# GpSimd scales half of layer 1's expert weights in place of ScalarE, with a new order of steps

**Profile.** How to read it: one execution, slowest core, us unless ns; L and a number is a source line. 1 busy time by engine, 2 the same in 40 slices (tenths; PEclk the granted TensorE clock), 3 DMA queues, 4 the chain that set the end, 5 groups by cost and what they waited for, 6 DMA issues and landing times.

```text
span 243.6 us, 5005 instructions; the slowest of 8 cores (241.7 to 243.6 us)
## 1 busy us (share of the span) xinstructions
PE 228.5 (94%) x1645; PEld 178.4 (73%) x1645; DVE 195.9 (80%) x512; ACT 160.6 (66%) x391; POOL 143.0 (59%) x190
## 2 busy tenths in 40 slices
PE   8489999899999999999989998999998999999994
PEld 8478879766777886678757866687776777887873
DVE  0489599998998999664855686688995999999894
ACT  2102883385987689996899989866573665765650
POOL 4144503456566365724224653999999999999220
PEclk9959999999999999999999999999999999999999
DMA  5999999455778950000200000845002002002002
GB/s 179 258 289 316 374 332 287 169 182 174 225 262 214 308 205 2 3 0 3 88 1 0 4 0 5 200 130 190 1 1 86 3 0 86 1 0 89 0 0 86
DMA packets 7488, 28.95 MB, mean 119 GB/s; under 512 B 976, under 2 KB 1064, under 8 KB 5544
## 3 DMA queue, kind: packets, MB, share of 16 engines
q1 hardware_dynamic: 7464, 28.64, 37.2%
HBM read 26.51 MB, written 2.13 MB: 118 GB/s over the span
## 4 chain that ended last, share of the span: by engine, by line
PE 45%; DVE 18%; POOL 15%; DMA 7%; issue 7%; ACT 5%; SPq 1%; DVEq 0%; POOLq 0%; ACTq 0%
POOL h L689 9%; DMA table_sb<-table 7%; PE ps L736 5%; POOL stored_lo L693 5%; DVE bn L1131 4%; PE ps L831 4%; PE ps L715 4%; PE ps L739 4%; PE ps L718 4%; PE ps L737 4%; PE ps L716 3%; PE ps L844 2%; DVE x_pos L1215 2%; DVE stored_lo L1295 2%; PE ps L775 2%
## 5 line engine op out<-in xcount | busy, mean ns | idle before, releaser
L1131 DVE BATCH_NORM_STATS2 bn<-ring 128x6 f32<-128x256 f32 x128 | 44.3, 411 | 10.6 <-DMA ring<-x_pos 10.5
L689 POOL TENSOR_TENSOR h<-h,w_buf 128x512 f32<-128x512 f32 x36 | 49.9, 1411 | 2.8 <-ACT w_buf L1094 2.8
L682 POOL TENSOR_TENSOR h_lo<-h_raw,h_hi 128x512 fp32r<-128x512 f32 x18 | 23.2, 1291 | 28.6 <-ACT h_hi L1051 28.6
L1053 ACT ACTIVATE h_hi<-ps 128x512 fp32r<-128x512 f32 x46 | 27.4, 600 | 13.0 <-PE ps L739 11.4
L1290 DVE SCALAR_TENSOR_TENSOR h_lo<-ps,h_hi 128x512 fp32r<-128x512 f32 x46 | 31.1, 683 | 4.5 <-ACT h_hi L1053 4.2
L693 POOL TENSOR_TENSOR stored_lo<-h,stored_hi 128x512 fp32r<-128x512 f32 x18 | 25.7, 1433 | 7.4 <-ACT stored_hi L1070 7.4
L736 PE MATMUL ps<-h_hi,w_hi 128*128 128x512 f32 x64 | 28.1, 439 | 0.5 <-ACT h L1063 0.5
L1063 ACT ACTIVATE h<-ps,prm 128x512 f32<-128x512 f32 x36 | 24.4, 687 | 5.3 <-PE ps L739 4.9
L1070 ACT ACTIVATE stored_hi<-h 128x512 fp32r<-128x512 f32 x36 | 22.4, 632 | 8.3 <-POOL h L689 6.2
L944 PE MATMUL ps<-zeros 128*128 128x128 f32 x170 | 26.3, 311 | 1.0 <-POOL zeros L634 1.0
L715 PE MATMUL ps<-xn_hi,w_hi 128*128 128x512 f32 x64 | 26.9, 420 | 0.2
(11 more groups left out here) (155 smaller groups left out, 501.8 us busy)
## 6 DMA issues: line engine op xcount, KB each, us to landing
ring<-x_pos SPq DMA_DIRECT2D x15, 1024.0 KB, 7.3
w_buf<-route_rows SPq DMA_DIRECT2D x12, 256.0 KB, 10.1
x<-x_chan SPq DMA_DIRECT2D x4, 512.0 KB, 10.9
x_own<-x_own_in SPq DMA_DIRECT2D x4, 512.0 KB, 11.4
out<-x SPq DMA_DIRECT2D x8, 256.0 KB, 2.1
ring<-x_pos SPq DMA_DIRECT2D x2, 512.0 KB, 14.8
w_T_sb<-w_T SPq DMA_DIRECT2D x2, 512.0 KB, 15.8
wqk_sb<-wqk_T SPq DMA_DIRECT2D x1, 512.0 KB, 17.9
```

The costliest lines, as they stand in the source:

```text
L689: pool.tensor_tensor(h2[a][:], h2[a][:], w_buf[:, e, columns(j)], ALU.mult).then_inc(stored_weighed, 1)
L1131: op = dve.bn_stats(bn6[:, n % 2, h], chunk_view(k)[:, h].rearrange("p c j -> p (c j)"))
```

**Timings so far.**

| what | value |
|---|---|
| time, median of 3 runs | 246.12 us (246.01 to 246.19) |
| profiled execution: time | 245.38 us |
| profiled execution: span of the slowest core | 243.6 us |
| busy: PE, DVE, ACT, POOL | 228.5, 195.9, 160.6, 143.0 us |
| PE busy from 20 to 40 us | 19.14 of 20 us |
| PE busy from 60 to 80 us | 20.00 of 20 us |
| PE busy from 140 to 160 us | 18.41 of 20 us |
| POOL busy from 160 to 190 us | 30.00 of 30 us |
| granted TensorE clock from 20 us on | 1.00 |
| ACT scales layer 1, first and second half | at 27.70 and 31.27 us |
| POOL scales layer 2, both halves | at 28.78 us, 2.04 us in all |
| POOL idle after that | 8.35 us, until 39.17 us |
| ACT takes the first exponentials | at 33.19 us, after a wait for DVE |

**Task.**

```
x = x + conv_ref(layernorm_over_channels(x))     # attention over channels, gated
t = tokens(x)
h = relu(bn1(layernorm(t) @ W1[e] + b1[e]))      # for each of E = 8 experts
h = relu(bn2(h @ W2[e] + b2[e]))
y = h @ Wo[e] + bo[e]
t = t + sum_e y * softmax(mean(layernorm(t)) @ Wr + br)[e]
bn(h, g, b, m, v) = g * (h - m) * rsqrt(v + 1e-3) + b
```

**Patch.** A new step `scale_rest` on GpSimd scales the weights of experts 4 to 7 of layer 1, with one `tensor_scalar` (multiply, add) for each expert, between the folding of the parameters and the scaling of layer 2. ScalarE's second `scale_weights` step is gone. The second transpose step of layer 1 waits for the new semaphore. All four engines get a new `PLAN`; "busy" has 94 entries, where it had 85.

```diff
+    "scale_weights": (8,),
-    "scale_weights": (8, 11),
+    "scale_rest": (5,),
-    "scale_second": (5, 6),
+    "scale_second": (6, 7),
...
+                    if s == "scale_rest":
+                        pool.wait_ge(prm_ready, 1)
+                        pool.wait_ge(w_T_loaded[W1], 16)
+                        for e in range(E // 2, E):
+                            op = pool.tensor_scalar(w_T[W1][:, e], w_T[W1][:, e], scale_all[:, e:e + 1],
+                                                    tmp_all[:, e:e + 1], ALU.mult, ALU.add)
+                        op.then_inc(w1_rest_scaled, 1)
...
-                        pe.wait_ge((w_scaled, w2_scaled)[b], half + 1)
+                        pe.wait_ge(((w_scaled, w1_rest_scaled)[half], w2_scaled)[b], 1 if b == W1 else half + 1)
```

More of the change, by code:

```diff
@@ L79 @@
     "busy": (0, 1, 2, 3, 4, 5, 6, 7, 8, 9, 10, 11, 12, 13, 14, 15, 16, 17, 18, 19, 20, 21, 22, 23, 24, 26, 27, 28, 29,
[L80 to L94, removed]
[3 rows of a table removed]
-    "logits": (110, 167, 203, 227),
[3 rows of a table removed]
-    "logits_T": (116, 170, 204, 229),
-    "route_T": (235,),
-    "route_parts": (237, 238),
@@ L105 @@
[L105 to L125, removed]
@@ L126 @@
-    "norm_t": (52, 72, 115, 145, 164),
-    "xn_low": (55, 77, 124, 126, 149, 150, 169, 173),
[4 rows of a table removed]
[L132 to L139, removed]
@@ L140 @@
-    "low2": (None,) * 36 + (180, 181, 187, 189, 192, 197, 201, 202, 213, 214, 217, 223, 225, 229, 234, 235, 241, 244,
-        247, 252, 260, 261, 266, 270, 272, 275, 279, 280),
-    "add_experts": (210, 211, 230, 231, 255, 256, 281, 282),
[3 rows of a table added]
+    "sum": (25, 36, 48, 49, 51, 89, 103, 123, 128, 135, 138, 145, 152, 168, 175, 177, 184),
+    "wr_mean": (41,),
+    "proj": (56, 131, 155, 195),
+    "key_rows": (57, 139, 178, 211),
+    "weights_T": (59, 60, 64, 66),
+    "scores": (62, 134, 163, 199),
@@ new lines @@
+    "se1": (83, 144, 183, 215),
+    "se2": (87, 147, 185, 217),
+    "attn_T": (93, 151, 189, 221),
+    "values": (96, 97, 154, 158, 191, 193, 223, 224),
+    "x1_T": (100, 112, 159, 162, 194, 196, 226, 229),
+    "xn_T": (111, 125, 169, 170, 202, 203, 237, 238),
[3 rows of a table added]
+    "logits": (119, 173, 206, 232),
[3 rows of a table added]
+    "logits_T": (122, 176, 208, 235),
+    "route_T": (241,),
+    "route_parts": (243, 245),
+    "spread": (249, 254, 255, 258),
+    "layer3_stored": (257, 262, 265, 266, 273, 275, 283, 284, 285, 287, 288, 289, 292, 294, 302, 305, 306, 308, 310,
+        311, 312, 316, 319, 322, 325, 329, 333, 345, 356, 358, 359, 362, 363, 364, 366, 367),
@@ new lines @@
+    "layer3": (None,) * 36 + (260, 263, 267, 269, 278, 279, 293, 295, 296, 297, 299, 303, 315, 326, 331, 336, 337,
+        338, 341, 342, 348, 351, 352, 354, 361, 368, 369, 370),
+    "stats": (0, 1, 2, 3, 5, 6, 7, 8, 10, 11, 12, 13, 14, 16, 18, 19, 26, 27, 29, 34, 41, 43, 44, 45, 47, 49, 50, 52,
+        53, 57, 59, 62, 63, 65, 68, 69, 70, 72, 73, 76, 79, 81, 82, 83, 87, 88, 89, 90, 97, 99, 100, 102, 104, 107,
+        110, 111, 114, 116, 119, 120, 126, 127, 128, 129),
+    "var": (4, 9, 15, 17, 20, 36, 48, 56, 64, 75, 78, 86, 94, 103, 115, 121, 132),
@@ new lines @@
+    "newton": (21, 24),
+    "wr_centre": (22,),
+    "prm_var": (23,),
+    "centre": (25, 74, 105, 138),
+    "k_copy": (28, 80, 109, 143),
+    "low_weights": (30, 31, 37, 39),
+    "top": (32, 33, 84, 85, 122, 123, 145, 146),
+    "gate_sum": (35, 38, 92, 93, 133, 134, 152, 153),
+    "se_in": (40, 95, 135, 154),
+    "se_relu": (42, 96, 136, 156),
+    "gate": (46, 101, 139, 157),
+    "x1": (51, 55, 108, 112, 141, 142, 159, 160),
+    "norm_t": (54, 60, 117, 144, 163),
+    "xn_low": (58, 71, 124, 125, 148, 149, 169, 170),
[4 rows of a table added]
@@ new lines @@
+    "logits_add": (67, 130, 151, 165),
+    "low_bo": (162,),
+    "route_shift": (166,),
+    "route_share": (167,),
+    "route_low": (171, 174),
+    "weigh": (None,) * 36 + (177, 178, 182, 184, 190, 192, 196, 200, 203, 212, 213, 217, 222, 225, 232, 237, 238, 243,
+        245, 252, 255, 256, 260, 264, 268, 273, 276, 279),
+    "low2": (None,) * 36 + (179, 181, 185, 187, 193, 197, 199, 202, 205, 214, 215, 218, 223, 227, 235, 240, 242, 247,
+        251, 253, 257, 259, 263, 267, 270, 275, 278, 281),
@@ L143 @@
+    "stored_low_odd": (180, 183, 189, 195, 204, 206, 209, 216, 221, 224, 230, 234, 241, 248, 249, 271, 274, 277),
+    "add_experts": (208, 210, 228, 229, 262, 266, 280, 282),
     "column": (0,),
-    "root": (1, 2, 3, 4, 5, 17, 20, 27, 33, 37, 46, 47, 54, 63, 66, 81, 88),
+    "root": (1, 2, 3, 4, 5, 16, 19, 25, 32, 39, 41, 47, 53, 60, 73, 76, 85),
     "prm_root": (6,),
     "w1_sum": (7,),
-    "scale_weights": (8, 11),
-    "q_copy": (9, 43, 69, 104),
-    "high_weights": (10, 13, 14, 16),
@@ new lines @@
+    "q_copy": (9, 40, 63, 99),
+    "high_weights": (10, 11, 12, 15),
+    "exp": (13, 14, 44, 48, 82, 84, 111, 115),
+    "se_exp": (17, 55, 90, 120),
+    "attn_T_copy": (18, 58, 93, 124),
+    "x1_copy": (20, 24, 66, 69, 97, 101, 130, 133),
+    "root_t": (21, 26, 70, 100, 134),
+    "xn_rest": (22, 33, 74, 104, 138),
+    "xn_copy": (23, 34, 77, 78, 106, 107, 143, 145),
[3 rows of a table added]
+    "logits_copy": (29, 81, 110, 137),
+    "relu2": (30, 35, 38, 42, 45, 49, 51, 54, 57, 62, 64, 67, 71, 75, 80, 86, 88, 91, 95, 98, 102, 105, 112, 113, 116,
+        119, 121, 126, 127, 131, 135, 141, 146, 148, 151, 155),
@@ new lines @@
+    "high_wo": (123,),
+    "high_bo": (128,),
+    "route_exp": (140,),
+    "route_copy": (144,),
+    "route_high": (149, 154),
+    "spread_copy": (153, 159, 160, 161),
+    "stored_high": (157, 163, 165, 166, 170, 172, 174, 177, 179, 185, 186, 188, 189, 190, 192, 195, 196, 200, 201,
+        203, 205, 207, 209, 210, 214, 215, 218, 220, 224, 225, 233, 240, 242, 243, 245, 246),
+    "high2": (None,) * 36 + (162, 164, 168, 171, 175, 178, 181, 183, 187, 193, 194, 197, 202, 206, 212, 217, 219, 223,
+        227, 228, 230, 232, 235, 237, 239, 244, 247, 248),
@@ L174 @@
+    "pick": (0, 1, 2, None, None, 8, 9, 11, 14, 16, 17, 19, 21, 23, 27, 28, 30),
     "params": (3,),
     "params_w1": (4,),
-    "scale_second": (5, 6),
-    "xn_first": (9, 14, 26, 34, 41),
-    "low1_pool": (11, 13, 16, 19, 21, 22, 25, 27, 29, 31, 32, 33, 35, 36, 37, 39, 40, 42),
+    "scale_rest": (5,),
+    "scale_second": (6, 7),
+    "xn_first": (10, 12, 26, 34, 41),
+    "low1_pool": (13, 15, 18, 20, 22, 24, 25, 29, 31, 32, 33, 35, 36, 37, 39, 40, 42, 43),
     "low_wo": (38,),
-    "weigh_stored": (43, 44, 45, 48, 49, 50, 52, 53, 55, 56, 58, 59, 60, 62, 63, 65, 66, 69, 70, 71, 73, 74, 76, 77,
-        79, 80, 81, 82, 83, 85, 87, 88, 90, 91, 92, 94),
@@ L182 @@
-    "stored_low_even": (46, 47, 51, 54, 57, 61, 64, 67, 68, 72, 75, 78, 84, 86, 89, 93, 95, 96),
+    "weigh_stored": (44, 46, 47, 48, 50, 51, 53, 54, 56, 57, 59, 60, 61, 63, 65, 66, 68, 69, 70, 72, 73, 76, 77, 78,
+        80, 81, 83, 84, 86, 87, 89, 90, 91, 92, 93, 94),
+    "stored_low_even": (45, 49, 52, 55, 58, 62, 64, 67, 71, 74, 75, 79, 82, 85, 88, 95, 96, 97),
 }
@@ L187 @@
                 "route_share", "low_bo", "route_low", "add_experts")
-POOL_STEPS = ("params", "params_w1", "scale_second", "pick", "xn_first", "low_wo", "low1_pool", "weigh_stored", "stored_low_even")
+POOL_STEPS = ("params", "params_w1", "scale_rest", "scale_second", "pick", "xn_first", "low_wo", "low1_pool", "weigh_stored", "stored_low_even")
 SCALAR_STEPS = ("prm_root", "w1_sum", "scale_weights", "high_weights", "high_wo", "root", "q_copy", "exp", "se_exp", "attn_T_copy",
@@ L424, in build_program @@
         w2_scaled = sem("w2_scaled")
+        w1_rest_scaled = sem("w1_rest_scaled")
         weights_T_full = sem("weights_T_full")
```

**Forecast.** Bound: a VectorE, ScalarE and TensorE chain up to about 60 us, then TensorE, fully busy. Sum: 246.1 + 0.9 (later layer 1) - 1.6 (closed waits) = 245.4 us, 8 times in 10 between 243.9 and 247.4 us.

**After the run.** Change in run time: +0.68%.

The changed kernel took 247.91 us (median of 12 runs), beside 246.16 us for the kernel before on the same chips. The ratio is 1.0068, with a 95% interval of 1.0045 to 1.0090: slower by 1.7 us. Disturbed executions are left out of the ratio.

The account below looks back on a forecast made before the run.

Parts of the forecast that it names:

- The scaling moves free of charge: Before layer 1: GpSimd takes four scalings from ScalarE in 1.75 us, 27.7 to 29.5 us, and nothing waits there.
- ScalarE gains nothing by it: Start chain: ScalarE loses a 1.64 us scaling, off the path since it waited at 33.19 us for VectorE's maxima anyway.
- Layer 1 starts 0.9 us later: Start: transposes and fillers ahead of scores, low parts ahead of maxima and gate's sum, fillers before the gate: 0.9 us later.
- The waits of TensorE for the router, 1.6 us, close and give their time back: TensorE's waits for copied logits, route_T and w_buf, 0.9 + 0.4 + 0.3 = 1.6 us, close through earlier projection, norm and router product.
- GpSimd's stage of weighing keeps its work and place: GpSimd's weighing stage: same work, same place behind the first spread; no term in the sum.
- The counter-case: Later start kept, TensorE's waits stay or reappear before sums VectorE's statistics serve late: 247.1 us; slower by over 0.2%: 0.35.

**Why the prediction was wrong.**

It said 245.4 us: a start of layer 1 later by 0.9 us, against 1.6 us of waits that close. Measured: 247.91 us, 1.7 us slower than before where 0.7 us faster was forecast.

**The scaling moves free of charge: right.** Four scalings on GpSimd were put at 1.75 us and took 1.74 us, and nothing waited for them. With the scaling alone moved the kernel took 245.95 us beside 245.87 us.

**ScalarE gains nothing by it: right.** Its first exponentials waited for VectorE's maxima before, and with the scaling alone moved they start 7.3 us after the first mean, as before.

**Layer 1 starts 0.9 us later: right in size, half wrong in reason.** It starts 25.1 us after VectorE's first mean of the projection's input, where it started after 24.2 us. The prediction blamed transposes and fillers ahead of the scores and low parts ahead of the maxima and of the gate's sum (the fourth low part stands behind the gate's sum in the order, and ahead of the gate's input). The exponentials did start 0.9 us later (8.2 us after the first mean instead of 7.3), but ended at 11.1 instead of 11.2 us, because ScalarE no longer had two high parts (1.09 us) between them. With the gate's input put back ahead of the fourth low part, layer 1 moved by 0.1 us only (25.0 us). What delays it is one step on: parts of the statistics stand ahead of the gate on VectorE, and the sum `sum5` ahead of the attention's transpose on TensorE. With these put back as before layer 1 started at 24.4 us; with eight zero matmul steps fewer as well, at 24.0 us. That the size came out right is thus in part luck.

**The waits of TensorE for the router, 1.6 us, close and give their time back: this step failed.** They closed, all three. But the first spread starts 99.9 to 100.0 us after layer 1 on seven of the eight cores, where it started after 100.1 to 100.2 us: 0.2 us came back, not 1.6. Only two of the three waits, 1.3 us, lay ahead of the first spread. In their place TensorE now waits elsewhere for the other engines: 0.3 us for a low part of VectorE in the first unit, and at 93 to 130 us 0.2 us for normed tokens, 0.2 us for the gate's input and 0.3 us for a high part of ScalarE. TensorE does the same matmuls in that stretch, and its busy time in 100 us of it went from 97.84 to 98.12 us. The router's transpose does come earlier (95.1 us after layer 1 on most cores, 97.2 before), but the spread stands behind the same 36 layer 2 and 38 layer 1 steps, so it can come earlier only by what TensorE idles less in all. The first of the new waits came with the order ahead of layer 1, since the kernel with that order alone has it too; which moves opened the others was not tested.

**GpSimd's stage of weighing keeps its work and place: right, but a cost in it was missed.** On most cores it lasts 93.4 us from spread to end in both. But the new order puts VectorE's low parts so close to the gap between two products on GpSimd that some cores miss it: the same operation of VectorE then takes 1.84 instead of 0.67 us, and after two such collisions the core has lost 1.0 us (94.4 us). With the old order there this happened on none of 24 cores, with the new one on 17 of 56.

**The counter-case, a later start that is kept while waits reappear, was what happened.** It had the waits reappear before sums; they reappeared before layer steps, the norm and the gate. Its 247.1 us held only the start.

The main cause of the measured outcome is the new order, not the move of the scaling. It starts layer 1 0.9 us later on every core, and nothing behind takes that up: with only the order ahead of layer 1 new, and all behind it old, the kernel took 247.55 us beside 245.87 us, 0.9 us of it ahead of layer 1 and 0.6 us between layer 1 and the spread. In the changed kernel the stretches behind layer 1 are as long as before within 0.2 us on most cores, so 0.7 to 0.9 of the 1.7 us are shown.

The rest is an estimate. Over eleven executions of the changed kernel, beside 38 of the kernel before that were taken with the experiments, a core's span is 243.9 us on average, where it was 242.8 us (1.1 us more); the slowest core's span is 245.8 us on average, where it was 244.3 us (1.5 us more). The collision fits both figures: 1.0 us on some three cores in ten is 0.3 us on average, and since the time is that of the slowest of eight cores, one of them is enough. But no run took the collision out of the changed kernel, and in the profiled execution the core with the collision took 244.9 us, while the slowest, with 245.2 us, was one whose first mean came late (26.6 us, the others 23.8 to 25.8; before, 24.1 to 25.9). About 0.3 us more lie outside the cores' spans: the execution's time is 1.9 to 2.6 us above the slowest span (2.1 on average), where it was 1.7 to 1.9 (1.8 on average). All kernels with 94 zero steps show such a rise (averages of 1.9 to 2.1 us), and those with 85 or 86 do not (1.8 us each); its cause stays open.

The old start could not simply be put ahead of the new rest: layer 1 came back to 24.1 us, but the kernel took 248.09 us, because VectorE then lacked the two parts of the statistics that the new rest counts on, and TensorE waited 2.2 us for low parts. After that wait the granted clock of TensorE fell to 0.50 on four of the eight cores, which cost these another 1.2 us.

**What to carry to other kernels.**

Where one engine is nearly full, add up all its idle time over the same work, and not only the waits that an edit closes: closing 1.3 us of waits ahead of the spread gave 0.2 us, because others opened. An order table of four engines is one piece: six edits put back a part of the old start, and none brought the time clearly below that of the changed kernel, and what three of them won ahead of layer 1 was lost behind it. Test a move of work apart from the new order that comes with it; here the move alone was neutral (245.95 us beside 245.87 us). And look at the granted clock of every core when one core's stretch is longer than another's with the same waits.

**What the runs showed of the hardware that was not expected.**

The same program on eight cores splits into two groups by whether a VectorE operation comes just ahead of a GpSimd operation or just behind it (1.26 or 1.27 us after the start of GpSimd's pair): 20.6 to 21.0 us or 23.2 to 23.4 us for the same 18 low parts, and 1.0 us in the end. The slow group is not bound to a core: with the gate's input put ahead of the fourth low part it was cores 0 to 3 and 7, in the changed kernel core 5. An order that puts such a pair on the edge pays through the slowest core.

A single wait of TensorE can cost more than its own length. In the four kernels in which TensorE waited 1.7 us for the first unit's low part, the granted clock fell from 1.00 to 0.50 (1.2 GHz) within 1.1 us after the end of the wait on 14 of 32 cores, and the stretch from layer 1 to the spread took 1.2 us longer there (2.2 to 2.3 us where a further wait of 0.6 us came on top). In the 40 cores of the five kernels whose waits in that stretch all stayed below 1.0 us the clock was 1.00 from layer 1 to the spread. Why some cores with the same wait keep the clock was not tested.

A late load can lengthen one core's stretch, too. On core 0 of the changed kernel the piece of x that was asked for at 69.8 us took 10.3 us to land (6.9 to 7.9 us on the others), VectorE waited 0.7 us for it, and the core kept those 0.7 us to the end.
